# Cross-attention block on one core: the next batch's transposes one slot later, the first batch's fill reordered, and the last head's probabilities transposed by TensorE

### What is the reference?

```python
q = (inputs_q @ Wq).reshape(b, sq, H, HD) * (1.0 / np.sqrt(HD))
k = (inputs_kv @ Wk).reshape(b, skv, H, HD)
v = (inputs_kv @ Wv).reshape(b, skv, H, HD)
scores = jnp.einsum('bqhd,bkhd->bhqk', q, k)
attn = jax.nn.softmax(scores, axis=-1)
ctx = jnp.einsum('bhqk,bkhd->bqhd', attn, v).reshape(b, sq, H * HD)
return ctx @ Wo
...
x = x + jnp.tanh(g_xattn[0]) * _L0_xattn_ref(_layernorm(x, axis=-1), ctx_2048, Wq, Wk, Wv, Wo)
x = x + jnp.tanh(g_ffn[0]) * _L0_ffn_ref(_layernorm(x, axis=-1), router_gate, expert_gate_up, expert_down)
```

### What was edited?

- The six flips of the next batch stand in slots 9 to 14 (before: 8 to 13), and the layer norm and the splits are spread differently over slots 1 to 3, 14 and 15.
- Fill slot: wk of head 0 is loaded first and split by itself (low half on VectorE), then ctx, x, wq, wv. The norm stands ahead of k and v, and the eight later fills stand in one row.
- Last head: the exponentials go into last_probs (in the stage tensor). There are no block transposes and no moves; TensorE transposes the probabilities of one 128-wide key tile at a time ("turn") into the banks of ps_scores, and the splits read them from there. Slot 64 has its own list, DRAIN_STEPS. Low halves in slot 63 are shared between VectorE and GpSimd, in slot 64 all are on VectorE.

```diff
         stage = sb("stage", [P, 3, QT, D])
-        last_moved = stage[:].rearrange("p f t d -> p (f t d)")[:, 0:NB * QT * ST * BLK].rearrange(
-            "p (a t s j) -> p a t s j", a=NB, t=QT, s=ST)
+        last_probs = stage[:].rearrange("p f t d -> p (f t d)")[:, 0:QT * SK].rearrange("p (t k) -> p t k", t=QT)
...
-        FIRST_STEPS = [("fill", 0), ("fill", 1), ("fill", 2), ("fill", 3), ("split", 0), ("ln_stats", (0, 1, 2, 3)),
-                       ("k", 0), ("wv", 0), ("ln_aggr", 0), ("ln_std", 0), ("v", 0), ("v", 1), ("ln_rstd", 0),
-                       ("ln_rows", (0, 1, 2, 3)), ("fill", 4), ("fill", 5), ("v", 2), ("fill", 6), ("fill", 7), ("v", 3),
-                       ("fill", 8), ("fill", 9), ("q", 0), ("fill", 10), ("fill", 11), ("k", 1), ("wqk", 0)]
-
-        LAST_STEPS = [("norm", 0), ("s", 0), ("e", 0), ("s", 1), ("e", 1), ("o", 0), ("t", 0), ("p", 0), ("s", 2), ("e", 2),
-                      ("t", 1), ("p", 1), ("o", 1), ("s", 3), ("e", 3), ("p", 2), ("t", 2), ("o", 2), ("p", 3), ("t", 3),
-                      ("move", 0), ("o", 3), ("wo", 0), ("pv", 0), ("p", 4), ("pv", 1), ("p", 5), ("pv", 2), ("p", 6), ("pv", 3),
-                      ("p", 7), ("pv", 4), ("pv", 5), ("pv", 6), ("pv", 7), ("ot", 0)]
+        FIRST_STEPS = [("split_k", 0), ("fill", 0), ("fill", 1), ("fill", 2), ("fill", 3), ("split_q", 0), ("wv", 0),
+                       ("ln_stats", (0, 1, 2, 3)), ("ln_aggr", 0), ("ln_std", 0), ("ln_rstd", 0), ("ln_rows", (0, 1, 2, 3)),
+                       ("k", 0), ("v", 0), ("v", 1), ("fill", 4), ("fill", 5), ("fill", 6), ("fill", 7),
+                       ("fill", 8), ("fill", 9), ("fill", 10), ("fill", 11), ("v", 2), ("v", 3), ("q", 0), ("k", 1), ("wqk", 0)]
+
+        LAST_STEPS = [("norm", 0), ("s", 0), ("e", 0), ("s", 1), ("e", 1), ("o", 0), ("s", 2), ("e", 2), ("o", 1),
+                      ("s", 3), ("e", 3), ("o", 2), ("o", 3), ("p", 0), ("p", 1), ("p", 2), ("p", 3), ("wo", 0),
+                      ("pv", 0), ("p", 4), ("pv", 1), ("p", 5), ("turn", 0), ("turn", 1), ("turn", 2), ("turn", 3),
+                      ("pv", 2), ("p", 6), ("pv", 3), ("p", 7), ("pv", 4), ("pv", 5), ("pv", 6), ("pv", 7), ("ot", 0)]
+        DRAIN_STEPS = [("norm", 0), ("p", 0), ("o", 0), ("p", 1), ("o", 1), ("pv", 0), ("turn", 4), ("p", 2), ("o", 2),
+                       ("pv", 1), ("turn", 5), ("p", 3), ("o", 3), ("pv", 2), ("turn", 6), ("p", 4), ("pv", 3), ("turn", 7),
+                       ("p", 5), ("wo", 0), ("pv", 4), ("p", 6), ("pv", 5), ("p", 7), ("pv", 6), ("pv", 7), ("ot", 0)]
 
         FILL_SOURCE = [("ctx", 0), ("x", 0), ("ctx", 1)]
         CONV_SOURCE = [("ctx", 0), ("ctx", 1), ("x", 0)]
+        CONV_ORDER = (0, 1, 2, 3, 8, 9, 4, 5, 6, 7, 10, 11)
         LOW_ON_DVE = (2, 3, 6, 7)
-        LOW_ON_POOL = (0, 1, 4, 5, 8, 9, 10, 11)
+        LOW_ON_POOL = (0, 1, 8, 9, 4, 5, 10, 11)
 
         PREPARATION = {
-            1: [(("q", 0), [("ln_stats", (0, 1))]), (("v", 2), [("ln_stats", (2, 3))])],
-            2: [(("k", 0), [("ln_aggr", 0)]), (("t", 0), [("ln_std", 0)]),
-                (("q", 0), [("ln_rstd", 0), ("ln_rows", (0, 1))]), (("v", 2), [("ln_rows", (2, 3))])],
-            **{8 + part: [(("k", 0), [("flip", part)])] for part in range(6)},
-            14: [(("t", 0), [("high", 0), ("high", 1), ("high", 2), ("high", 3), ("low", 0), ("low", 1)]),
-                 (("q", 0), [("low", 2)]), (("v", 2), [("low", 3)])],
+            1: [(("k", 0), [("ln_stats", (0, 1))]), (("q", 0), [("ln_stats", (2, 3))]), (("v", 2), [("ln_aggr", 0)])],
+            2: [(("q", 0), [("ln_std", 0)]), (("v", 2), [("ln_rstd", 0), ("ln_rows", (0, 1))])],
+            3: [(("k", 0), [("ln_rows", (2, 3))])],
+            **{9 + part: [(("k", 0), [("flip", part)])] for part in range(5)},
+            14: [(("k", 0), [("flip", 5)]), (("t", 0), [("high", 0), ("high", 1), ("high", 2), ("low", 0), ("low", 1)]),
+                 (("q", 0), [("high", 3), ("low", 2)]), (("v", 2), [("high", 8), ("low", 3), ("low", 8)]),
+                 (("v", 3), [("high", 9), ("low", 9)])],
             15: [(("e", 0), [("high", 4), ("high", 5), ("low", 4), ("low", 5)]),
                  (("k", 0), [("high", 6), ("high", 7), ("low", 6), ("low", 7)]),
-                 (("t", 0), [("high", 8), ("high", 9), ("high", 10), ("high", 11), ("low", 8), ("low", 9), ("low", 10)]),
-                 (("pv", 0), [("low", 11)])]}
+                 (("t", 0), [("high", 10), ("high", 11), ("low", 10), ("low", 11)])]}
...
+        turn_banks = fill_banks[0:4]
...
-            exists = {"s": has(n, 0, N), "e": has(n, 0, N), "t": has(n, 0, N), "p": has(n, 1, N + 1), "pv": has(n, 1, N + 1),
...
-            steps = list(FIRST_STEPS if filling(n) else LAST_STEPS if n == N - 1 else STEPS)
+            steps = list(FIRST_STEPS if filling(n) else LAST_STEPS if n == N - 1 else DRAIN_STEPS if n == N else STEPS)
...
             def first_loads():
+                sp.dma_start(wqk_raw[:, 1], wk_v[0]).then_inc(wk_first_loaded, 16)
                 for part in range(2):
                     sp.dma_start(stage[:, 0, 2 * part:2 * part + 2], ctx_v[0, 0][:, 2 * part:2 * part + 2]
                                  ).then_inc(ctx_loaded[part], 16)
-                load_weights(-1)
                 sp.dma_start(xn, x_v[0]).then_inc(x_loaded, 16)
+                sp.dma_start(wqk_raw[:, 0], wq_v[0]).then_inc(wq_first_loaded, 16)
+                sp.dma_start(wv_raw[:], wv_v[0]).then_inc(wv_loaded, 16)
                 sp.dma_start(stage[:, 1], ctx_v[0, 1]).then_inc(ctx_loaded[2], 16)
                 sp.dma_start(acc[:], x_v[0]).then_inc(acc_moved, 16)
 
@@ -372,19 +380,16 @@
...
-                if has(n, 0, N):
+                if has(n, 0, N - 1):
                     if n == 0:
                         sp.wait_ge(blocks_done, QT)
-                    elif n < N - 1:
+                    else:
 
 
                         sp.wait_ge(pT_low[1], ST // 2 * n)
-                    else:
-
-                        sp.wait_ge(blocks_done, QT * N)
-                    for a in range(NB if n < N - 1 else NB // 2):
+                    for a in range(NB):
                         for c in range(NB):
-                            sp.dma_start(rows_moved(n)[BLK * c:BLK * (c + 1), a],
+                            sp.dma_start(moved[BLK * c:BLK * (c + 1), a],
...
-                    elif kind == "p" and low_on_pool(n, i):
+                    elif kind == "p" and i % 2 and n < N:
                         if i == ST - 1 and n < N - 1:
 
                             pool.wait_ge(pT_low[0], ST // 2 * n)
                             pool.wait_ge(blocks_done, QT * (n + 1))
-                        low(in_blocks(pT[1][:, i % PRING]), by_query(rows_moved(n - 1)[:, :, :, i]), in_blocks(pT[0][:, i % PRING]),
-                            pT_high, ST * (n - 1) + i + 1, pT_low[i % 2])
+                        low(in_blocks(pT[1][:, i % PRING]), by_query(moved[:, :, :, i]), in_blocks(pT[0][:, i % PRING]),
+                            pT_high, ST * (n - 1) + i + 1, pT_low[1])
...
-                        split_wqk(-1)
+                    if kind == "split_k":
+                        act.wait_ge(wk_first_loaded, 16)
+                        high(wqk[0][:, 1], wqk_raw[:, 1], wk_first_high)
+                    elif kind == "split_q":
+                        act.wait_ge(wq_first_loaded, 16)
+                        high(wqk[0][:, 0], wqk_raw[:, 0], wqk_high)
...
-                        if QT * n + i >= 2:
+                        if n == N - 1:
+                            act.wait_ge(conv_low_dve, len(LOW_ON_DVE) * (B - 1))
+                            act.wait_ge(conv_low_pool, len(LOW_ON_POOL) * (B - 1))
+                        elif QT * n + i >= 2:
                             act.wait_ge(blocks_done, QT * n + i - 1)
-                        nc.scalar.activation(probs[:, i % 2], ps_scores[i % 2][:], ACT.Exp,
+                        nc.scalar.activation(probs[:, i % 2] if n < N - 1 else last_probs[:, i], ps_scores[i % 2][:], ACT.Exp,
                                              bias=neg_max[:, ring, i:i + 1],
                                              accum_out=row_sum[:, ring, i:i + 1]).then_inc(exp_done, 1)
-                    elif kind == "move":
-
-                        act.wait_ge(blocks_done, QT * N)
-                        for a in range(NB // 2, NB):
-                            for c in range(NB):
-                                nc.scalar.dma_start(rows_moved(n)[BLK * c:BLK * (c + 1), a],
-                                                    blocks[BLK * a:BLK * (a + 1), c]).then_inc(blocks_moved, 16)
                     elif kind == "p":
 
 
-                        if i == 0:
+                        if n == N:
+                            act.wait_ge(turned, i + 1)
+                        elif i == 0:
                             act.wait_ge(blocks_moved, MOVED * n)
                         if ST * (n - 1) + i >= PRING:
```

(85 more changed lines are left out.)

### What did one profiled run look like?

The page is one execution under the profiler, slowest core; times in us unless marked ns, Lnnn a source line. Parts: engine busy times, 40 slices in busy tenths (PEclk is TensorE's granted clock), DMA queues, the critical chain, the costliest instruction groups (busy, mean ns, idle before and its releaser), DMA issues. The chain is left out here.

```text
span 2217.9 us, 29385 instructions
## 1 busy us (share of the span) xinstructions
PE 2073.4 (93%) x10494; PEld 1751.3 (79%) x10494; DVE 1462.9 (66%) x2113; ACT 1096.6 (49%) x1992; POOL 825.7 (37%) x570
## 2 busy tenths in 40 slices
PE   6999999999999999999999999999999994749995
PEld 5888888888888887888888878888888883637774
DVE  3776776677766776768667767666666664673332
ACT  3455555465555554655555546555555542523332
POOL 1233333353333333533333334433333323154552
PEclk9999999999999999999999999999999997559998
DMA  3655555446555554456655544464444433734666
GB/s 116 150 129 135 124 124 120 97 110 164 127 142 123 123 119 105 115 144 152 145 123 122 124 119 114 114 152 111 117 114 113 112 92 104 242 106 87 106 107 142
DMA packets 249487, 276.42 MB, mean 125 GB/s; under 512 B 100984, under 2 KB 182904, under 8 KB 249280
## 3 DMA queue, kind: packets, MB, share of 16 engines
q1 hardware_dynamic: 238928, 248.69, 45.8%
q0 software_dynamic: 9888, 24.81, 5.8%
q10 hardware_dynamic: 528, 1.05, 0.2%
HBM read 118.40 MB, written 26.02 MB: 65 GB/s over the span
## 5 line engine op out<-in xcount | busy, mean ns | idle before, releaser
L405 POOL TENSOR_TENSOR pT_lo<-moved,pT_hi 128x512 fp32r<-128x512 f32 x256 | 331.6, 1306 | 648.3 <-ACT pT_hi L440 609.2
L469 ACT ACTIVATE probs<-ps_scores,neg_max 128x1024 f32<-128x1024 f32 x256 | 285.8, 1117 | 144.5 <-DVE neg_max L556 124.4
L556 DVE TENSOR_REDUCE neg_max<-ps_scores 128x1 f32<-128x1024 f32 x256 | 313.4, 1224 | 34.1 <-PE ps_scores L23 23.0
L563 DVE STREAM_TRANSPOSE blocks<-probs 128x1024 f32<-128x1024 f32 x256 | 316.2, 1235 | 2.1 <-DMA moved<-blocks 2.1
L21 PE MATMUL ps_proj<-wvp_hi,ctxT_hi 128*128 128x256 f32 x1024 | 292.5, 286 | 12.2 <-DVE kT_second_lo L534 8.0
L440 ACT ACTIVATE pT_hi<-moved 128x512 fp32r<-128x512 f32 x504 | 276.7, 624 | 43.5 <-DMA moved<-blocks 43.1
L23 PE MATMUL ps_proj<-wvp_hi,ctxT_lo 128*128 128x256 f32 x1024 | 291.7, 285 | 0.0
L22 PE MATMUL ps_proj<-wvp_lo,ctxT_hi 128*128 128x256 f32 x1024 | 291.7, 285 | 0.0
L534 DVE TENSOR_TENSOR v_lo<-ps_proj,v_hi 128x256 fp32r<-128x256 f32 x256 | 106.0, 415 | 181.2 <-ACT v_hi L440 180.3
L21 PEld LDWEIGHTS ps_proj<-wvp_hi,ctxT_hi 128*128 128x128 f32 x1024 | 197.7, 193 | 23.0 <-DVE kT_second_lo L534 7.9
L21 PE MATMUL ps_oT<-pT_hi,v_hi 128*128 128x512 f32 x512 | 203.6, 398 | 10.2 <-POOL pT_lo L405 9.1
(11 more groups left out here) (216 smaller groups left out, 4388.5 us busy)
## 6 DMA issues: line engine op xcount, KB each, us to landing
moved<-blocks SPq DMA_DIRECT2D x1008, 128.0 KB, 2.4
wqk_raw<-in_L_xattn_Wq_dram SPq DMA_DIRECT2D x64, 256.0 KB, 3.2
wqk_raw<-in_L_xattn_Wk_dram SPq DMA_DIRECT2D x64, 256.0 KB, 3.5
wv_raw<-in_L_xattn_Wv_dram SPq DMA_DIRECT2D x32, 512.0 KB, 5.0
wo_raw<-in_L_xattn_Wo_dram SPq DMA_DIRECT2D x64, 256.0 KB, 2.6
w_raw<-_ffn_expert_gate_up_dram SPq DMA_DIRECT2D x32, 256.0 KB, 3.2
stage<-in_ctx_dram SPq DMA_DIRECT2D x96, 64.0 KB, 2.5
stage<-in_x_dram SPq DMA_DIRECT2D x4, 1024.0 KB, 6.2
```

Source lines behind the costliest of these rows:

```text
L405: nc.gpsimd.tensor_tensor(out, whole, high.bitcast(F32), ALU.subtract).then_inc(ready, 1)
L469: nc.scalar.activation(probs[:, i % 2], ps_scores[i % 2][:], ACT.Exp, bias=neg_max[:, ring, i:i + 1], accum_out=row_sum[:, ring, i:i + 1]) ...
L556: nc.vector.tensor_reduce(neg_max[:, ring, i:i + 1], ps_scores[i % 2][:], AX_X, ALU.max, negate=True).then_inc(max_ready, 1)
L563: nc.vector.transpose(blocks[:, :, i].rearrange("p c k j -> p k c j"), probs[:, i % 2].rearrange("p (k c j) -> p k c j", c=NB, j=BLK)).the ...
```

### What were the times without the change?

| what | before |
|---|---|
| median of 3 runs | 2218.2 us (2215.54 to 2221.83) |
| profiled execution: its own time, its span | 2219.71 us, 2217.9 us |
| TensorE busy over the span | 2073.4 us, 93% |
| VectorE, ScalarE, GpSimd busy | 1462.9, 1096.6, 825.7 us |
| TensorE busy, 0 to 60 us | 39.05 us |
| TensorE busy, 60 to 1822 us | 1740.75 us |
| TensorE busy, 1822 to 1871 us | 32.23 us |

### Faster or slower?

Change in run time: -0.81%.

| what | before | after |
|---|---|---|
| median of 4 runs | 2218.64 us (2215.54 to 2221.83) | 2201.13 us (2199.14 to 2203.78) |
| ratio, 95% interval | | 0.9919 (0.9905 to 0.9933) |
| span of the profiled execution | 2217.9 us | 2198.7 us |
| first scores of slot 0 begin | 48.98 us | 33.96 us |
| from there to the first scores of slot 63 | 1773.42 us | 1778.56 us |

The change makes the kernel 17.5 us, or 0.8%, faster. The lower four lines cut both traces at the same instructions. The start is 15.0 us shorter, the end of the attention stage 7.6 us, and the 63 slots between are 5.1 us longer, though that is where 12 us were to come from. The experts' code is the same in both.

The account below looks back on a forecast made before the run. It took TensorE to bound nearly all of the attention stage, so only its standing still could pay: 12 us inside batches, 9 at the start and 7 at the end sum to 28 us, giving 2190 us, range 2180 to 2204 us.

Parts of the forecast that it names:

- 12 us in the slots: Inside a batch: flips one slot later no longer wait for x ahead of the addition into acc; 3 times about 4 us saved.
- 9 at the start: Fill slot: most of 11.4 us of TensorE waits goes through reordered loads, splits and norm; net 9 us saved.
- 7 at the end: Last head: block moves and the 5.33 us wait for pT_lo go, 32 transposes come in; net 7 us saved.
- about 1 us at a batch's boundary: Batch boundaries: each waits about 1 us, and the reordering there can give or cost as much.
- three waits of TensorE in the fill slot: Start: waits for wqk_lo (4.3), wvp_lo (4.1) and the normalized rows (3.0), 11.4 us, most of which goes.
- Two costs set against them: Start: wk ahead of ctx delays first transposes about 1 us; eight fills in a row wait for VectorE, 1 to 2 us.
- 32 block moves of the last head: End: the last head's 32 block moves and ScalarE's issuing of 16 of them go.
- the 2 us given to it: Last slot: 12 VectorE operations of about 0.7 us between ScalarE's high halves; the slot estimated 2 us shorter.
- The rival: Slots 14 and 15: reordered preparation queues ScalarE or VectorE, some 10 us at three boundaries, ending near 2220 us; no separate chance.

### Why the prediction had the sign and the range, and was wrong in the middle

The prediction was 2190 us, from 12 us in the slots, 9 at the start and 7 at the end. Measured were 2201.13 us against 2218.64, 17.5 us less instead of 28. Below, "the slots" are the stretch from the first scores of slot 0 to those of slot 63, 1773.4 us before and 1778.6 us after, and the end is what follows up to the attention's last store.

**The main cause of the gain is the start.** The first scores begin at 33.96 us instead of 48.98. With the new start alone the kernel took 2204.68 us beside 2222.04 us for the kernel before (ratio 0.9921, 0.9904 to 0.9937), which is as much as the whole change brings. The end gives 7.6 us more, and the slots between take 5.1 us back.

**The step that failed: the slots inside a batch.** The prediction put the flips' 12 us down as the whole effect of the new preparation, and said of its reordering only that it could give or cost about 1 us at a batch's boundary. Two things were wrong in it.

- It did not look at what else had moved. The layer norm's statistics of the next batch's x went from ahead of q to ahead of the first k of slot 1, where x has not landed: its load is issued behind the 16 block moves of the slot before, and VectorE waited for it three times, 22.5 us in all. With the statistics back at their old places in slot 1 the changed kernel took 2179.14 us, and its 63 slots fell from 1778.6 to 1754.5 us. One entry moved the other way in the kernel before, the statistics of the first two row tiles, made that 21 us slower in the slots (2243.22 us beside 2221.51). The change thus took away one wait for a DMA at the head of VectorE's queue and set up another like it, in each of the first three batches.
- The flips were priced by TensorE's idle time alone. With the flips alone one slot later the kernel before lost 17.2 us in its slots (2201.74 us), not 12.

**What a wait costs beyond its idle time is the clock, and that is shown.** The granted clock is 1.00 when TensorE runs at 2.4 GHz and 0.50 when it runs at 1.2 GHz. After the wait of 5.50 us in the second batch it was 0.50 for the next stretch, and 12 products of 512 columns stood 0.43 us apart instead of 0.23, or 2.4 us more. With the idle time filled by products that nothing reads, and VectorE's waits for x as they were, the clock stayed at 1.00 behind the waits of the second and third batch and the slots were 5.3 us shorter. The Trainium skill (TensorE: Matmul & The Clock Gate, "HAM oscillation — how this bites in real kernels") says that a wait for a DMA between runs of matmuls can let the array's clock fall, so that the next run starts at half rate. This trace agrees, with 0.50 between 524 and 528 us.

The traces of all eight kernels bear it out over the whole middle. The fourth column is an estimate, half of the time that TensorE was busy at a granted 0.50 (17.8 us in the changed kernel):

| kernel | slots, us | TensorE idle | lost at half clock | what is left |
|---|---|---|---|---|
| before | 1773.4 | 21.3 | 6.8 | 1745.3 |
| before, flips one slot later | 1756.2 | 9.2 | 1.7 | 1745.3 |
| before, statistics early | 1794.4 | 35.4 | 14.1 | 1744.9 |
| before, new start | 1771.6 | 20.2 | 6.2 | 1745.3 |
| changed | 1778.6 | 24.9 | 8.9 | 1744.8 |
| changed, statistics at their old places | 1754.5 | 9.4 | 0.0 | 1745.1 |
| changed, old preparation | 1769.4 | 18.9 | 5.2 | 1745.3 |
| changed, idle time filled (14.4 us of products) | 1773.2 | 12.2 | 1.7 | 1744.9 |

The last column is the slots less the idle time, the clock's part and, in the last row, the added products. It is the same within 0.6 us, so idle time and clock are all that the middles of these kernels differ by. The flips' 17.2 us are 12.1 us of idle time and 5.1 us of clock. The 24.1 us of the early statistics are 15.5 and 8.9 us; 3.3 us of the latter fall in slot 1, where waits of 4.3 and 2.3 us stand close together. The kernel with the statistics at their old places has slots 1.7 us shorter than the one with the flips alone; that is one stretch at half clock in slot 1 which it lacks, while the idle times are alike. So 17.2 and 1.7 us less and 24.1 us more are the 5.1 us that the slots grew.

That the time fell inside the stated range is in part luck: the flips and the start brought 5 and 6 us more than forecast, which covered a part of the 24 us that the forecast did not have.

**The start: right cause, too small a size, 9 us against 15.0.** The prediction named three waits of TensorE in the fill slot (4.3, 4.1 and 3.0 us). They fell to 0.3 us and 1.9 us for another operand; with a new wait of 0.4 us that is 8.8 us. A wait of 1.7 us for ctxT_lo ahead of the second k went as well. Two costs set against them did not come. Loading wk ahead of ctx moved the first transposes from 6.36 to 6.40 us, not by 1 us, and no wait shows up between the eight fills. And again the clock was left out: from 24 to 36 us the kernel before ran at a granted 0.65, with 36 products for v 0.21 us apart; in the changed kernel most of them stand 0.12 us apart, which is about 3 us. Some 1.5 us of the 15.0 are left, about half of them in the first 12 products for k, which took 5.0 us and take 4.2.

**The end: right in size, 7 us against 7.6, but not in its parts.** The prediction counted 32 block moves of the last head, 16 of them issued by ScalarE; there are 16, of which ScalarE issues 8, in 5.1 us. Its sum does not use the count. From the first scores of slot 63 to the low half of its oT it was 29.8 us and is 22.3, so all of the gain lies there, ahead of the last slot. There the products with v no longer wait for GpSimd behind ScalarE's issuing of moves, and the first four turns take 3.5 us of TensorE that was waiting. The last slot, from one oT_lo to the next, took 11.8 us and takes 11.7; the 2 us given to it did not come. Over the whole end TensorE was idle for 14.4 us and is for 6.8, and by the same estimate the slow clock costs 3.3 us less; the added transposes take some 3 us of that back.

**The rival.** The strongest way to the other side that the prediction named was that the new order of slots 14 and 15 would cost 10 us at each of three batch boundaries. No such wait shows up there. A loss of nearly that size, 24.1 us in three times, did come, from the statistics in slot 1.

### What carries over to other kernels?

When a table of steps changes, price every entry that moved, not the one that the change is named for: hold the new place of each one that reads a DMA's data against the landing time in the trace. The Trainium skill (DMA: Bandwidth & Descriptors, "Rules for kernel authors") says to issue a DMA early and to wait on its semaphore late; the traces agree, as flips one slot later gave 17.2 us and statistics some instructions earlier cost 24.1. VectorE, which works its list in order, was only 66% busy and still stopped TensorE when a wait stood at its head, and each long wait cost its idle time and the slow clock behind it.

### What did the runs show of the hardware?

- In the middle of work at full clock a wait of TensorE of 5.50 us was followed by products at a granted 0.50, from 523.72 to 528.97 us. With 22 products that nothing reads in that wait, the granted clock behind it was 1.00, and the products that count began at nearly the same time (523.81 us).
- Waits of 4.05, 4.27 and 3.57 us in the kernel before were each followed by a stretch at a granted 0.50 (391 to 394, 845 to 848 and 1299 to 1302 us); in the kernel with the flips one slot later, without these waits, no such stretch stands there.
- In the changed kernel the 16 transposes at the very start took 3.65 us, and 16 in the fill slot at a granted 1.00 took 1.91 us. The first four turns of the last head, 16 transposes too, took 3.48 us, at a granted 0.58 from 1826 to 1830 us, some 2 us behind a wait of 2.53 us.
- The experts' stretch, the same code in all eight kernels, ranged from 347.6 to 351.3 us. The 1.7 us by which it was shorter after the change is therefore not put down to the change.
